# First layer of a two-layer adaLN model: where a slot's second-tile scores stand among its last dense products

**Profile.** How to read it: one execution, slowest core, us unless ns; L and a number is a source line. 1 busy time by engine, 2 the same in 40 slices (tenths; PEclk the granted TensorE clock), 3 DMA queues, 4 the chain that set the end, 5 groups by cost and what they waited for, 6 DMA issues and landing times. The chain is left out here.

```text
span 2968.5 us, 51611 instructions
## 1 busy us (share of the span) xinstructions
PE 2771.0 (93%) x19492; PEld 1833.8 (62%) x19492; DVE 1723.5 (58%) x5077; ACT 1402.0 (47%) x3113; POOL 819.9 (28%) x829
## 2 busy tenths in 40 slices
PE   6889999888799999999999999999999787899998
PEld 3556666664456565656666665656566444478887
DVE  4667777767766565656565555656663688631113
ACT  3666676652445454554545454545442232232224
POOL 1001111113433333323232333333332210035551
PEclk8999999999899999999999999999999899899999
DMA  5111111002554545545555546454441000213325
GB/s 147 19 19 19 19 19 19 14 4 74 169 157 118 155 131 170 160 134 150 146 165 155 158 125 176 122 168 124 143 132 61 11 15 15 71 43 84 76 81 195
DMA packets 218343, 294.19 MB, mean 99 GB/s; under 512 B 23075, under 2 KB 155174, under 8 KB 213984
## 3 DMA queue, kind: packets, MB, share of 16 engines
q1 hardware_dynamic: 209264, 270.37, 31.5%
q0 software_dynamic: 7680, 16.32, 2.1%
q10 hardware_dynamic: 1152, 4.19, 0.4%
HBM read 159.45 MB, written 127.50 MB: 97 GB/s over the span
## 5 line engine op out<-in xcount | busy, mean ns | idle before, releaser
L1576 PE MATMUL bank<-w,gT 128*128 128x256 f32 x2048 | 478.7, 385 | 2.6 <-ACT gT L1494 2.6
L1543 PE MATMUL bank<-h2T,w 128*128 128x512 f32 x1024 | 452.7, 595 | 0.0
L1576 PEld LDWEIGHTS bank<-w,gT 128*128 128x128 f32 x2048 | 379.2, 190 | 90.5 <-issue 44.1
L1494 ACT ACTIVATE gT<-bank,vec 128x512 f32<-128x512 f32 x256 | 175.9, 687 | 425.4 <-PE bank L1543 425.4
L1543 PEld LDWEIGHTS bank<-h2T,w 128*128 128x128 f32 x1024 | 192.1, 190 | 219.6 <-issue 215.2
L609 ACT ACTIVATE y<-y,least 128x128 f32<-128x128 f32 (+3 forms) x512 | 252.0, 554 | 51.5 <-DVE least L479 51.5
L1166 POOL TENSOR_TENSOR prob<-prob,rsum 128x512 f32<-128x512 f32 (+1 forms) x256 | 232.0, 932 | 150.4 <-DVE rsum L1347 150.3
L479 DVE CUSTOM_DVE_ANT_0 y<-bank,mask 128x128 f32<-128x128 f32 (+3 forms) x512 | 223.9, 485 | 71.1 <-PE bank L706 70.2
L1438 ACT ACTIVATE prob<-prob,least 128x256 f32<-128x256 f32 (+1 forms) x512 | 238.2, 466 | 2.2 <-DVE least L1324 2.2
L1324 DVE CUSTOM_DVE_ANT_0 prob<-bank,mask 128x256 f32<-128x256 f32 (+1 forms) x512 | 164.3, 387 | 121.2 <-PE bank L1531 121.2
L1514 PE MATMUL bank<-wtok,hT 128*128 128x512 f32 x512 | 226.5, 595 | 1.3 <-ACT hT L1429 1.3
(11 more groups left out here) (326 smaller groups left out, 4834.6 us busy)
## 6 DMA issues: line engine op xcount, KB each, us to landing
turned_probs<-prob_blocks SPq DMA_DIRECT2D x128, 256.0 KB, 5.5
probT<-turned_probs SPq DMA_DIRECT2D x32, 1024.0 KB, 5.9
turned_rows<-score SPq DMA_DIRECT2D x252, 128.0 KB, 3.1
score<-turned_rows SPq DMA_DIRECT2D x63, 512.0 KB, 3.6
turned_probs<-prob_blocks SPq DMA_DIRECT2D x128, 192.0 KB, 3.1
probT<-turned_probs SPq DMA_DIRECT2D x32, 768.0 KB, 5.0
w<-in_W SPq DMA_DIRECT2D x8, 1024.0 KB, 8.1
turned_queries<-kneg SPq DMA_DIRECT2D x128, 64.0 KB
```

The lines of the kernel that those rows point to most:

```text
L1494: nc.scalar.activation(gT[:, m, :], M[m % 2][:, :], ACT.Gelu, bias=vec[:, h // B, 4 * KD + m:4 * KD + m + 1])\
L1543: ins = nc.tensor.matmul(M[m % 2][:, :], w1[:, k, m * P:(m + 1) * P], h2T[:, k, :], start=(k == 0), stop=(k == KD - 1))
L1576: ins = nc.tensor.matmul(M[i][:, (t % 2) * D:(t % 2 + 1) * D], gT[:, m, t * P:(t + 1) * P], w2[:, m, :], start=(m == 0), stop=(m == MF - 1))
```

**Starting point.**

| | us |
|---|---|
| median of 3 runs | 2975.95 |
| lowest and highest | 2972.04, 2979.30 |
| profiled execution, its own time | 2970.31 |
| its span | 2968.5 |
| TensorE busy in products | 2771.0 (93% of the span) |
| VectorE busy | 1723.5 (58%) |
| ScalarE busy | 1402.0 (47%) |
| mean granted clock of TensorE | 0.978 |

**Computes.**

```python
h = _layernorm(x) * (1 + ca) + sa
x = x + ga * attention0(h)
h = _layernorm(x) * (1 + cb) + sb
x = x + gb * ffn0(h)

# attention0
q, k, v = (proj(q_w), proj(k_w), proj(v_w))          # 16 heads of 16
scores = einsum('bhid,bhjd->bhij', q, k) / scale + alibi
attn = softmax(where(causal, scores, -inf))
out = einsum('bhij,bhjd->bhid', attn, v).transpose(0, 2, 1, 3).reshape(b, l, D_MODEL) @ o_w

# ffn0
xr = mu_r * x + (1 - mu_r) * x_prev ; xk = mu_k * x + (1 - mu_k) * x_prev
out = sigmoid(xr @ W_r.T) * (square(relu(xk @ W_k.T)) @ W_v.T)
```

**Change tried.** On TensorE, `parts[4]` and the dense pieces of `parts[5]` now come before `scores(n, 2)`, and the values after it. In `work_of` the values stand last in `parts[5]` instead of first, which changes the order of banks and of read-outs on ScalarE where `parts[5]` has a dense piece (q = 2: BT1; q = 3: L1, for batches up to 5). The orders within VectorE's program are not changed.

```diff
@@ work_of
     if 0 <= n - 1 < SLOTS:
-        parts[5].insert(0, ("AV", n - 1, 0))
+        parts[5].append(("AV", n - 1, 0))
     return parts
@@ layer0, tensor
                 work(parts[3])
                 if turns:
                     turn_probs(m, (9, 10))
+                work(parts[4])
+                work(parts[5][:-1] if turns else parts[5])
                 if live:
                     scores(n, 2)
-                work(parts[4])
-                work(parts[5])
+                if turns:
+                    work(parts[5][-1:])
```

**Forecast.** The prediction took TensorE to bound the kernel in the first layer. Its terms, 13.5 + 5 + 2 - 4 - 2 = 14.5 us slower, gave 2990 us, with a range of 2981 to 2997.

**After the run.** New time over old: 1.0082, so slower.

The changed kernel took 2997.62 us (median of 6 runs, 2992.71 to 3005.86) where the kernel before took 2975.16 (6 runs in the same comparison): ratio 1.0082, 95% interval 1.0060 to 1.0103. It is 22.5 us slower; the forecast was 14 us slower, and the time lies 0.6 us above the range.

The account below looks back on a forecast made before the run.

Parts of the forecast that it names:

- Fourth slots: Fourth slots of batches 1 to 5: values wait for the bank VectorE frees late, 2.7 us longer each, 13.5 us in all.
- Second slots: Second slots of seven batches: two dense pieces in front delay VectorE's normalisation by 0.5 to 1 us, 5 us in all.
- Joins: First and third slots of a batch: about 0.2 us won per slot where dense pieces are moved, some 4 us gained.
- The two terms on the norm: Batches 6 and 7: residual sum and next norm end later, 2 us lost; elsewhere a shorter norm wait, 2 us gained.
- The strongest counter-case: Values behind scores join without drain, next slot's waits absorb the waits: 0.3 us in 32 slots, 2966 us; chance faster 0.04.

**Why the prediction was wrong.**

**The main cause of the 22.5 us.** TensorE, which bounds the first layer, waits for VectorE ahead of the values. In the fourth slots of batches 1 to 5 the values took a bank that VectorE reads out only behind four minima, and those it could start only when the moved scores were there: a wait of 2.92 us where there was none. In second slots a wait that was there grew from 1.57 to 2.22 us. With only the read-out of dense results put ahead of the minima on VectorE, and TensorE's new order kept in full, the waits fell to 0.43 us or to nothing and the kernel was faster than before: 2956.2 us against 2968.3, ratio 0.9948. That shows the cause. Behind these waits TensorE's granted clock fell to half in the second slots of batches 2 to 6, and 80 instructions that take 2.39 us took 3.87. With idle array time filled by products nobody uses, and the waits' ends where they were, the kernel took 2985.6 us against 2998.9 for the changed kernel beside it and 2975.7 for the kernel before. In the profiled executions, from the first scores to those of the last slot, the changed kernel is 23.7 us longer than the kernel before, the filled one 12.0. The kernel before itself lost some 4 us to the lower clock in that stretch, and the filled one about 1; with these set aside the waits, less what the joins give, come to an estimated 15 us, and the rest of the 23.7, 8 or 9 us, is what the changed kernel loses to the clock beyond the kernel before.

**The step that failed: a wait was priced at its own length.** The forecast added up lengths of waits and gains at joins, 14.5 us in all, and had no term for the clock. Measured, the waits less the joins are an estimated 15 us, and with the idle time filled the kernel's median was 10 us above that of the kernel before (ratio 1.0038); the changed kernel's 22.5 us have the clock's share on top. The profile before had a hint in TensorE's timeline: one group of values behind a wait of 1.57 us took 3.97 us there.

```profile
606.94 3.97 PE L734 MATMUL bank<-probT,vt 128*32 128x128 f32 x80 [1.57 <-DVE y L494]
```

The Trainium skill, "TensorE: Matmul & The Clock Gate", section "HAM oscillation — how this bites in real kernels", describes a kernel in which a wait in every tile has the array throttled each time, so that each next tile starts cold. The trace agrees in part: in both profiled executions of the changed kernel the values behind the wait ran at the lower clock in five of seven second slots, and in one of five fourth slots.

**Fourth slots: right.** The forecast was 2.7 us each in batches 1 to 5, for a wait on the bank that VectorE frees late; measured were 2.64 us in batches 2 to 5. (In batch 1 it was 3.23, with the lower clock in both kernels.) The reasons held too: the bank that the values take, the four minima, the two operations of 0.69 us. With the values put back into their old turn at the banks the slot was 0.47 us longer than before, and the kernel's ratio to the kernel before 1.0038, where the changed kernel has 1.0082.

**Second slots: right without the clock.** The forecast was 0.5 to 1 us in each of seven, for two dense pieces ahead of VectorE's normalisation; with the idle time filled they were 0.88 to 0.92 longer in six of them. Of this, 0.65 is the longer wait ahead of the values, and 0.20 a wait of the transposes ahead of the scores for another of VectorE's sums (L528). In the changed kernel five were 2.4 us longer.

**Joins: right, a little small.** The forecast was 0.2 us in first and third slots. Measured were 0.20 in first slots and 0.35 in third ones, where one more dense piece moved.

**The two terms on the norm: one near, one missed.** In batches 6 and 7 a later residual sum was to cost 2 us. The slot behind batch 6 was 0.46 us longer with the idle time filled (a copy on VectorE now stands right behind the sum and the norm's statistics, and TensorE's wait for it grew from 0.44 to 1.10 us), and behind the last scores TensorE waits longer for the norm (before, then after):

```profile
648.42 1.09 PE L767 MATMUL bank<-ident,xn 128*128 128x128 f32 x4 [3.04 <-DVE xn L467]
...
673.46 1.08 PE L767 MATMUL bank<-ident,xn 128*128 128x128 f32 x4 [4.45 <-DVE xn L467]
```

A shorter wait for the layer norm was to give 2 us back; the wait in the first slot stayed at 0.36 us. That the rest of the sum came so near in spite of this is in part luck.

**The strongest counter-case: false as to the time, true as to the join.** It said that values straight behind scores join without a drain; they do, 0.65 us after the scores' start. It also said that the waits would be absorbed by the next slot's; they were not: TensorE's waits for VectorE's copies, the largest group, stayed at 34.0 us in 44 (33.3 in 44 before).

**What to carry to other kernels.**

When one engine's order is changed, read the order of those who empty its buffers: a result that waits behind another operation, which itself waits for the piece just moved, holds the buffer for both. Move the reader with the writer; here that turned 0.8% slower into 0.5% faster. And price a new wait on TensorE at its length and at what the clock may take behind it: in five second slots the wait grew by 0.65 us, and the clock took another 1.5 behind it.

**What was unexpected on the hardware.**

- The length of the wait doesn't decide whether the clock falls. In the changed kernel it fell behind 2.22 us in the second slots of batches 2 to 6, and not behind 2.92 us in the fourth slots of batches 2 to 5. In the kernel before with only VectorE's order changed, a group of values took 4.06 us behind a wait of 0.38 us. With the values in their old turn at the banks, where the batches recur every 78.4 us, the values behind the same 2.22 us took 2.39 us in six cases of seven.
- It came at the same five places in two executions of the changed kernel. There the batches recur every 81.9 us, without the clock's loss every 80.4, as with both waits filled. With four products in the waits of second slots, it fell in the fourth slots of batches 1 to 3 instead (4.50 us at 268.93). The Trainium skill, "TensorE: Matmul & The Clock Gate", section "What's actually happening", says of what the chip watches that it is free-running and "doesn't reset when your kernel starts". That a rhythm of the kernel which keeps step with the chip's makes all five fall fits this, but no run varied the rhythm alone: it is argued, not shown.
- Products without use, in a wait, made the kernel faster by 13.3 us (2998.9 to 2985.6): filling time with work left the work behind it at the full clock.
